# Attention and expert layers on one core: wide router product, other order of the rounds, fewer operations in the expert mask, full-height last down product

### What is the reference?

```python
# attention, for each batch
query = ctx @ Wq.T + bq; key = ctx @ Wk.T + bk
attention = softmax(query @ key.T)                        # 512 x 512
x = x + tanh(g_xattn[0]) * einsum('bln,bmn->blm', layernorm(x), attention)
# experts, over all 2048 tokens x2d = layernorm(x)
scores = softmax(x2d @ wg_router.T)                       # 32 experts
topk_w, topk_idx = top_k(scores, 6); topk_w /= sum(topk_w) + 1e-20
y  = sum over the 6 of topk_w * (silu(xe @ w_gate) * (xe @ w_up)) @ w_down   # F = 352, capacity 768 rows
sh = silu(x2d @ ws_gate) * (x2d @ ws_up) @ ws_down        # shared expert, F = 704
x = x + tanh(g_ffn[0]) * (y + sh)
```

### Which lines change?

- Router, batches 0 to 2: the router's weights (hi and lo, padded to 128 columns) become the stationary operand and 512 tokens the moving one, 8 matmuls into bank 6; ScalarE copies the result, TensorE turns it back in four pieces as one more unit of the sequence ("lg"). Batch 3 keeps the old form.
- Order: energies 0 and 1 of the next batch, their row maxima and exponentials move to the end of a round; two chunks of the shared expert's gate and up products stand between the last turns of the probabilities and the attention product; the four exponentials of the router stand together at the end of the shared part, and the weights of the chosen experts are worked out after the attention product. The rounding of the shared expert's weights on ScalarE moves ahead of round 1.
- Expert mask: one comparison over all six places and one maximum, instead of eleven operations and a copy.
- Shared down product: the lo matmul of the 64-row chunk runs on 128 partitions, its weights standing twice.

```diff
@@ -160,16 +160,16 @@
-                routT=sa("routT", [P, KD, 2, E], F32R),
+                routT=sa("routT", [P, KD + 1, 2, E], F32R),
-                score=sa("score", [P, LT, E]), mask=sa("mask", [P, LT, E]), chosen=sa("chosen", [P, LT, E]),
+                score=sa("score", [P, LT, E]), equal=sa("equal", [P, LT, TOPK, E], BF16),
...
@@ -739,6 +745,18 @@
                                bias=A["shift"][:, LT + lt:LT + lt + 1], scale=A["rstd"][:, LT + lt:LT + lt + 1]
                                ).then_inc(xn_done, 1)
+            def copy_wide(s):
+
+                act.wait_ge(wide_psum, s + 1)
+                if s:
+                    act.wait_ge(h_lo_done, KS * s)
+                act.activation(logits_sb[:], wide_logits[:], ACT.Copy).then_inc(wide_copied, 1)
+
+            def logits_hi(s):
+                u, par = unit(s, "lg")
+                act.wait_ge(tp_psum, u + 1)
+                act.activation(A["logit_lo"][:], by_tile(bank[par][:])[:, :, E:2 * E], ACT.Copy).then_inc(tp_hi, 1)
+
             def route_exp(f, lt):
                 if lt == 0 and f:
                     act.wait_ge(routed, f)
...
@@ -784,95 +802,78 @@
             norm_prob(0, 3)
             for mt in range(LT):
                 att_hi(0, mt)
...
+            for t in range(KS):
+                gate_up_hi(t)
+            for r in range(B):
+                if r:
+                    copy_wide(r - 1)
                     norm_prob(r, 0)
                     norm_prob(r, 1)
...
                     x_hi(r, 0)
                     x_hi(r, 1)
+                    soft(r, 2)
+                    logits_hi(r - 1)
+                    soft(r, 3)
+                    shared_silu(r - 1, 0)
                     norm_x(r, 2)
                     norm_x(r, 3)
...
+                    shared_h_hi(r - 1, 0)
                     norm_prob(r, 2)
                     norm_prob(r, 3)
+                    shared_silu(r - 1, 1)
                     att_hi(r, 0)
                     att_hi(r, 1)
...
+                    shared_h_hi(r - 1, 1)
+                    shared_silu(r - 1, 2)
                     x_hi(r, 2)
                     x_hi(r, 3)
...
+                    shared_h_hi(r - 1, 2)
+                    shared_silu(r - 1, 3)
                     att_hi(r, 2)
                     att_hi(r, 3)
...
+                    shared_h_hi(r - 1, 3)
+                    for i in range(4, KS):
+                        shared_silu(r - 1, i)
+                        shared_h_hi(r - 1, i)
+                    for lt in range(LT):
+                        route_exp(r - 1, lt)
...
+                xn_hi(r, 2)
+                if r + 1 < B:
+                    norm_x(r + 1, 0)
+                    norm_x(r + 1, 1)
+                    soft(r + 1, 0)
+                    soft(r + 1, 1)
+                    xn_hi(r, 3)
+                    if r == 0:
+                        down_hi(4)
+                        down_hi(5)
+                else:
...
@@ -1030,9 +1031,13 @@
             def down_lo(k):
                 dve.wait_ge(sw_hi_done, KS + k + 1)
-                m = P if k < KS - 1 else HALF
-                dve.tensor_tensor(dn_lo[0:m, k, :], dn_raw[0:m, k, :], dn_hi[0:m, k, :], ALU.subtract
-                                  ).then_inc(sw_ready, 1)
+                if k < KS - 1:
+                    ins = dve.tensor_tensor(dn_lo[:, k, :], dn_raw[:, k, :], dn_hi[:, k, :], ALU.subtract)
+                else:
+                    dve.tensor_tensor(dn_lo[HALF:P, k, :], dn_raw[0:HALF, k, :], dn_hi[0:HALF, k, :], ALU.subtract)
+                    ins = dve.tensor_tensor(dn_lo[0:HALF, k, :], dn_raw[0:HALF, k, :], dn_hi[0:HALF, k, :],
+                                            ALU.subtract)
+                ins.then_inc(sw_ready, 1)
...
@@ -1118,45 +1126,60 @@
                 dve.nop(nofuse=True)
                 dve.bn_aggr(A["mv"][:, LT + lt, :], A["stats"][:, LT + lt, :]).then_inc(stats_done, 1)
-            def best(f, lt):
-
-                t = f * LT + lt
-                dve.wait_ge(logit_psum, t + 1)
+            def logits_lo(s):
+                u, par = unit(s, "lg")
+                dve.wait_ge(tp_hi, u + 1)
+                dve.tensor_tensor(A["logit"][:], by_tile(bank[par][:])[:, :, 0:E], A["logit_lo"][:], ALU.add
+                                  ).then_inc(tp_lo, 1)
+
+            def best_of(f, tiles):
+
+                dve.nop(nofuse=True)
+                for lt in tiles:
+                    dve.max(A["top8"][:, lt, :], A["logit"][:, lt, :]).then_inc(top_link, 1)
+                dve.wait_ge(top_link, f * LT + tiles[-1] + 1)
+                dve.nop(nofuse=True)
+                for lt in tiles:
+                    dve.max_index(A["top_at"][:, lt, :], A["top8"][:, lt, :], A["logit"][:, lt, :]
+                                  ).then_inc(index_done, 1)
+                rows = slice(tiles[0], tiles[-1] + 1)
+                dve.tensor_scalar(A["neg_top"][:, rows], A["top8"][:, rows, 0], -1.0, None, ALU.mult
+                                  ).then_inc(top_done, len(tiles))
+
+            def best_wide(f):
+                dve.wait_ge(tp_lo, unit(f, "lg")[0] + 1)
+                best_of(f, range(LT))
+
+            def best_last(lt):
+                dve.wait_ge(logit_psum, lt + 1)
                 ps = logit_bank(lt)
-                dve.tensor_copy(A["logit_lo"][:], ps[:, E:2 * E]).then_inc(logit_link, 1)
-                dve.wait_ge(logit_link, t + 1)
-                dve.tensor_tensor(A["logit"][:, lt, :], ps[:, 0:E], A["logit_lo"][:], ALU.add).then_inc(logit_done, 1)
-                dve.wait_ge(logit_done, t + 1)
-                dve.nop(nofuse=True)
-                dve.max(A["top8"][:, lt, :], A["logit"][:, lt, :]).then_inc(top_link, 1)
-                dve.wait_ge(top_link, t + 1)
-                dve.nop(nofuse=True)
-                dve.max_index(A["top_at"][:, lt, :], A["top8"][:, lt, :], A["logit"][:, lt, :]
-                              ).then_inc(index_done, 1)
-                dve.tensor_scalar(A["neg_top"][:, lt:lt + 1], A["top8"][:, lt, 0:1], -1.0, None, ALU.mult
-                                  ).then_inc(top_done, 1)
+                dve.tensor_copy(A["logit_lo"][:, lt, :], ps[:, E:2 * E]).then_inc(logit_link, 1)
+                dve.wait_ge(logit_link, lt + 1)
+                dve.tensor_tensor(A["logit"][:, lt, :], ps[:, 0:E], A["logit_lo"][:, lt, :], ALU.add
+                                  ).then_inc(logit_done, 1)
+                dve.wait_ge(logit_done, lt + 1)
+                best_of(B - 1, range(lt, lt + 1))
             def choose_mask(f):
                 rows = slice(f * LT, (f + 1) * LT)
-                iota_all = iota_e[:].rearrange("p (a e) -> p a e", a=1).to_broadcast([P, LT, E])
+                iota_all = iota_e[:].rearrange("p (a b e) -> p a b e", a=1, b=1).to_broadcast([P, LT, TOPK, E])
                 dve.wait_ge(index_done, (f + 1) * LT)
                 link(dve.tensor_copy(A["top_f"][:], A["top_at"][:]))
-                for k in range(TOPK):
-                    at_k = A["top_f"][:, :, k:k + 1].to_broadcast([P, LT, E])
-                    link(dve.tensor_tensor(A["mask" if k == 0 else "chosen"][:], iota_all, at_k, ALU.is_equal))
-                    if k:
-                        link(dve.tensor_tensor(A["mask"][:], A["mask"][:], A["chosen"][:], ALU.add))
-                dve.tensor_copy(mask_bf[:, rows, :], A["mask"][:]).then_inc(mask_done, 1)
+                first_k = A["top_f"][:, :, 0:TOPK].rearrange("p t (k a) -> p t k a", a=1).to_broadcast([P, LT, TOPK, E])
+                link(dve.tensor_tensor(A["equal"][:], iota_all, first_k, ALU.is_equal))
+                dve.tensor_reduce(mask_bf[:, rows, :], A["equal"][:].rearrange("p t k e -> p t e k"), AX, ALU.max
+                                  ).then_inc(mask_done, 1)
...
@@ -1300,79 +1325,81 @@
             x_lo(0, 3)
             for mt in range(LT):
                 att_lo(0, mt)
+            gate_up_lo(0)
+            gate_up_lo(1)
+            gate_up_lo(2)
+            dve.wait_ge(tanh_done, 1)
             for r in range(B):
                 shared, first = r > 0, r == 1
                 if shared:
...
+                    if first:
+                        gate_up_lo(3)
                     x_lo(r, 0)
...
                     row_max(r, 2)
                     row_max(r, 3)
...
+                    x_lo(r, 1)
+                    logits_lo(r - 1)
+                    best_wide(r - 1)
+                    shared_h(r - 1, 0)
                     recip(r, 2)
                     recip(r, 3)
+                    if first:
+                        gate_up_lo(4)
+                        dve.wait_ge(iota_done, 11)
+                    shared_h_lo(r - 1, 0)
+                    shared_h(r - 1, 1)
                     att_lo(r, 0)
                     att_lo(r, 1)
...
+                    shared_h_lo(r - 1, 1)
                     if first:
                         gate_up_lo(5)
                     choose_mask(r - 1)
...
```

(170 more changed lines are left out.)

46 lines of the change are left out of this document (2 added, 44 removed).

### What did one profiled run look like?

How to read it: one execution, slowest core, us unless ns; L and a number is a source line. 1 busy time by engine, 2 the same in 40 slices (tenths; PEclk the granted TensorE clock), 3 DMA queues, 4 the chain that set the end, 5 groups by cost and what they waited for, 6 DMA issues and landing times. The chain is left out here.

```text
span 1066.6 us, 18095 instructions
## 1 busy us (share of the span) xinstructions
PE 1029.4 (97%) x5657; PEld 899.5 (84%) x5659; DVE 722.4 (68%) x1475; ACT 569.8 (53%) x1036; POOL 449.7 (42%) x422
## 2 busy tenths in 40 slices
PE   5898999998999999999999999999999999999996
PEld 4676787786787889999999899988899889998985
DVE  5557646546477877778777787777777768777551
ACT  4467255265223556565556556566555656556652
POOL 1100200100103366665665566655466555665523
PEclk9889999999999999999999999999999999999998
DMA  7300210100122587877787777877688777787835
GB/s 265 128 10 1 80 60 1 60 20 1 70 92 90 183 206 170 183 197 185 190 175 188 186 198 174 180 185 182 162 204 177 185 192 159 201 175 181 204 89 65
DMA packets 84355, 150.70 MB, mean 141 GB/s; under 512 B 8240, under 2 KB 43312, under 8 KB 84304
## 3 DMA queue, kind: packets, MB, share of 16 engines
q0 software_dynamic: 26000, 61.23, 30.2%
q1 hardware_dynamic: 58304, 88.81, 26.2%
HBM read 113.71 MB, written 36.31 MB: 141 GB/s over the span
## 5 line engine op out<-in xcount | busy, mean ns | idle before, releaser
L575 POOL DMA_INDIRECT out<-ys,add_idx x115 | 257.7, 2241 | 204.6 <-ACT ys L904 179.0
L1500 PE MATMUL bank<-eT,e_full 128*128 128x448 f32 (+1 forms) x512 | 183.5, 358 | 0.0
L1502 PE MATMUL bank<-eT,e_full 128*128 128x448 f32 (+1 forms) x512 | 180.7, 353 | 0.0
L1501 PE MATMUL bank<-eT,e_full 128*128 128x448 f32 (+1 forms) x512 | 180.6, 353 | 0.0
L566 POOL DMA_INDIRECT eg<-xn_rows,idx x128 | 135.4, 1058 | 62.9 <-issue 28.9
L1501 PE MATMUL bank<-e_down,ehT 128*128 128x512 f32 (+1 forms) x288 | 112.8, 392 | 0.0
L1500 PE MATMUL bank<-e_down,ehT 128*128 128x512 f32 (+1 forms) x288 | 112.7, 391 | 0.0
L1502 PE MATMUL bank<-e_down,ehT 128*128 128x512 f32 (+1 forms) x288 | 112.6, 391 | 0.0
L536 POOL TENSOR_SCALAR ve<-mv 128x1 f32<-128x1 f32 (+1 forms) x20 | 5.7, 286 | 240.8 <-DVE mv L1119 162.4
L917 ACT ACTIVATE eh<-bank 128x448 f32<-128x448 f32 (+1 forms) x64 | 33.4, 522 | 138.0 <-PE bank L1502 138.0
L1500 PEld LDWEIGHTS bank<-eT,e_full 128*128 128x128 f32 x512 | 96.2, 188 | 5.4 <-issue 0.2
(11 more groups left out here) (214 smaller groups left out, 2321.6 us busy)
## 6 DMA issues: line engine op xcount, KB each, us to landing
raw<-in_L_ffn_w_gate SPq DMA_DIRECT2D x32, 704.0 KB, 5.9
raw<-in_L_ffn_w_up SPq DMA_DIRECT2D x32, 704.0 KB, 4.4
raw<-in_L_ffn_w_down SPq DMA_DIRECT2D x32, 512.0 KB, 4.5
raw<-in_L_ffn_w_down SPq DMA_DIRECT2D x32, 192.0 KB, 4.9
x_sb<-in_x SPq DMA_DIRECT2D x4, 1024.0 KB, 8.5
xn_rows<-xn SPq DMA_DIRECT2D x16, 256.0 KB, 2.0
out<-x_sb SPq DMA_DIRECT2D x16, 256.0 KB, 2.0
ctx_sb<-in_ctx SPq DMA_DIRECT2D x4, 512.0 KB, 3.9
```

Source lines behind the costliest of these rows:

```text
L575: pool.indirect_dma_start(out=out_rows, in_=ys[j][0:rows, :], in_offset=None, out_offset=bass.IndirectOffsetOnAxis(ap=add_of(q, j)[0:rows, ...
L1500: pe.matmul(ps, lhs[0], rhs[0], start=start, stop=False)
L1501: pe.matmul(ps, lhs[0], rhs[1], start=False, stop=False)
L1502: return pe.matmul(ps, lhs[1], rhs[0], start=False, stop=stop)
```

### How fast was the old version?

| what | value |
|---|---|
| median of 3 runs | 1068.2 us (1067.71 to 1068.69) |
| profiled execution | 1068.37 us, span 1066.6 us |
| TensorE matmul busy | 1029.4 us (97% of the span) |
| VectorE busy | 722.4 us (68%) |
| ScalarE busy | 569.8 us (53%) |
| GpSimd busy | 449.7 us (42%) |
| mean granted TensorE clock | 0.983 |

### Did it help?

Faster: a run takes 1.6% less time than it did.

The changed kernel takes 1051.6 us (1049.85 to 1052.16) beside 1068.4 us: ratio 0.9842, 95% interval 0.9829 to 0.9854, so 16.8 us less. Its profiled execution has a span of 1050.3 us beside 1066.6 us.

A forecast was written before the change was run, and what follows sets the result against it. TensorE was taken to bound the rounds. Router 5.5, 64-partition matmul 1.7, waits 5.5 and clock 3, less 2.5 us of new wait, sum to 13.2 us saved: 1055 us predicted, between 1048 and 1063.

The forecast's parts named there:

- That TensorE bounds the rounds and a cut there moves the end: Rounds: TensorE is busy 97% of the span, idle only in a few short gaps, so savings of 13.2 us reach the end.
- That the experts, bound as before, carry the whole saving to the end: Experts after the rounds: they start that much earlier, as bound by TensorE as before, so the 13.2 us reaches the end.
- That waits of 5.5 us go: Before the attention product: gate and up chunks cover three gaps of 5.7 us waiting for the probabilities' lo part; 5.5 us counted.
- That the clock gives 3 us back: After such gaps the granted clock was 0.66 over 5 us, a loss of 1.7 us; fewer gaps give 3 us back.
- That the 64-row matmul costs its own 0.11 us more: Shared down product: the 64-partition matmul shows 498 ns beside 389 ns; 16 times 0.11 us saves 1.7 us.
- That the wide router saves 5.5 us and costs 2.5 us of new wait: Router, three batches: 8 wide matmuls and 4 turns replace 32 small matmuls, saving 5.5 us; waiting for rounding costs 2.5 us.
- That the mask and the grouped exponentials lie off the path: Expert mask and grouped router exponentials: they lie off TensorE's path and count for nothing.

### Why the time came near 1055 us, and why the sum behind it did not hold

The main cause of the gain is the new order of the rounds. With the order alone (narrow router, 64-row matmul, old mask) the kernel took 1049.8 us beside 1068.1 us, and TensorE's idle time between the first gate and up product and the first expert fell from 11.2 to 0.3 us. The full change took 1051.6 us, no better, because its further gains in the rounds were paid back in the experts.

- *That TensorE bounds the rounds and a cut there moves the end.* Right for the rounds: the first expert starts at 322.4 us in place of 348.4 us.
- *That the experts, bound as before, carry the whole saving to the end.* This step failed. The 26.0 us became 16.3 us in the span, because the experts took 707.8 us in place of 698.2 us from the first to the last start of their gate and up product. The cause is where their code lies. The change shortens TensorE's program by 125 instructions; a taken jump into an expert's code for three blocks of rows then lands one matmul, and in another expert 16 matmuls, ahead of a point where TensorE stops for 1.9 to 2.5 us and goes on 1.4 us after the end of an instruction packet. With 125 instructions that never run put in front of the code of experts 1 to 31, the kernel took 1045.3 us and the experts 698.2 us; with 131 that do run put into the kernel before, the stops appeared there (706.2 us for the experts). The Trainium skill, "Runtime: NRT & Kernel Launch", section "Instruction fetch mechanics", states that instructions come in 16 KiB blocks of 256, that crossing into the next is mostly hidden, and that a taken branch breaks the sequential prefetch, with a stall where its target is not in the blocks at hand. The trace agrees on the size (29 packets, 0.48 MB). Where a block ends cannot be seen in it; if the stops are such crossings, as the packets beside them suggest, a crossing right behind a taken branch was not hidden here, it cost 1.3 to 3.7 us of stop.
- *That waits of 5.5 us go.* Mis-sized: idle time fell by 9.3 us net of the new wait (11.2 to 1.9 us). Only the waits ahead of the attention product were counted, from a view that began at 100 us; 4.3 us before the turns of x, 3.2 of them just before 100 us, were left out, and 0.8 us for the shared expert's weights. These are the other waits of TensorE in the rounds of the kernel before:

```profile
PE bank L1513 <- DVE attT L1017: 4.3, 2, 3.2
PE bank L1500 <- DVE dn_lo L1034: 0.8, 1, 0.8
```

- *That the clock gives 3 us back.* Mis-sized: in the rounds of the kernel before the clock fell to 1.2 GHz four times, 1.7 us lost each, 6.8 us in all, and at their start it was still low from before, 2.2 us lost; in those of the changed kernel it stayed at 2.4 GHz. The 2.2 us are not clearly the change's: with the order alone 2.0 us were lost at that place again. The low clock at the start, and one of the four falls, behind the 3.2 us gap in the turns of x:

```profile
58.88:63.88 5.00, 5.00 (x14) 3.94 (x13) 4.23 (x12) 0.60 (x2) 0.05 (x1) 0.56 0.00 0
...
85.00:90.00 5.00, 2.08 (x10) 1.39 (x8) 2.49 (x6) 4.09 (x7) 0.00 (x0) 1.00 0.00 0
90.00:95.00 5.00, 4.75 (x18) 3.96 (x19) 4.66 (x15) 2.47 (x5) 0.00 (x0) 0.66 0.01 3
```

  The experts' two stops brought falls of the same kind back: some 5 us of their 10 us (clock 0.93 and 0.73, then 0.62 and 0.70, in stretches of 5 us).
- *That the 64-row matmul costs its own 0.11 us more.* Mis-sized by three: put back alone it cost 4.5 us in the time and 5.1 us between the first gate and up product and the first expert, where 1.7 us were counted. Its weight load does not run ahead under the matmul before it (0.35 us idle before that load), and the load behind it waits as well (0.25 us).
- *That the wide router saves 5.5 us and costs 2.5 us of new wait.* The new wait was there (3.4 us over three rounds, foreseen as 2.5). The saving net of it is 0.5 to 2.2 us up to the first expert, where 3.0 were counted. But its fewer instructions are what moved the experts' code: with narrow products in all batches and the rest of the change kept, the kernel took 1045.5 us, 6.1 us less than with the wide ones. With the wide ones and the experts' code put back by instructions that never run it took 1045.3 us, so that no gain of the wide form shows in the time; its profiled execution lost some 3 us more to the low clock at the start, which can hide one of this size.
- *That the mask and the grouped exponentials lie off the path.* The old mask in the new order left no wait of TensorE behind. The exponentials were not tried by themselves.

In sum the rounds gave 27.9 us: 9.3 us of idle time, 9.0 us of low clock, 5.1 us of the 64-row matmul, 1.4 us because six matmuls of energies moved ahead of the first gate and up product, about 2 us of the router's shorter products; some 1 us is not assigned. The start took 1.9 us more and the experts 9.6 us. That the forecast came near the time was luck: the gain of the rounds was counted at about half its size, and the loss in the experts was not foreseen.

### What carries over to other kernels?

When an instruction stream gets shorter or longer ahead of code with jumps, compare the time of the untouched code behind it: a stop without a semaphore inside a run of matmuls, with an instruction packet in it, can be paid for twice, once as idle time and again as low clock (three of the four stops here; the shortest, of 1.3 us, brought no low clock), and can be moved away by instructions that never run. Price a matmul by the distance of its start from its neighbours' starts, not by its own duration, and look for the waits of every stage that a new order touches, not only of the one that prompted it.

### What was not expected of the hardware?

An instruction with two waits on a semaphore that is already up cost TensorE 105 ns (131 of them moved its first turn to 15.67 us, 125 to 15.04 us). A matmul with 64 rows between ones with 128 cost 0.3 us more than one with 128 rows (0.32 and 0.43 us between starts in place of 0.23). Two stops of 1.9 and 2.5 us in the experts' matmuls cost 4.0 and 6.0 us; in all four stops seen, the matmuls went on 1.3 to 1.4 us after the end of an instruction packet.
